# A factorised interaction kernel: ids of the first one-hot set ahead, late weights and diagonal factors by timed DMA, one product behind the last turn

## The diff under test

- The ids for the gathers go first on SyncE's queue (before: ScalarE's). The ids of the first set have a semaphore of their own and go on ScalarE's queue, behind the row numbers; those of the other sets are also waited for apart from their tables.
- VectorE makes all eight comparisons of the first set before it waits for the table, and those of the next set between the two subtractions of a set.
- The one-hot products of the second and third set go to `z_ps` instead of `f_ps`, and wait for fewer copies. Seven products whose result is not used stand ahead of the first set.
- The pair matrices of stages 11 to 15 are loaded when the fields of the stage four before are made (before: all at the start). The weights of the network are loaded behind the fields of stage 12.
- For stages 8 to 15 the diagonal factor is moved by a DMA from `e_pair` to `e_diag` instead of by ScalarE.
- One of the four products of the third chunk of the first layer stands behind the last turn.
- `PLAN` and the places of ScalarE's and GpSimd's work are laid anew.

```diff
 ONE_HOT_BUFS = 2
+ONE_HOTS_BETWEEN = 3
+FIRST_PRODUCTS = 7
...
 K_GROUPS = [(0, 6)] + [(l * (l - 1) // 2, l * (l + 1) // 2) for l in range(4, STAGES)]
+K_GROUP_FROM = 4
+K_AT_ONCE, K_AHEAD = 10, 4
+WEIGHTS_BEHIND = 12
+FACTORS_BY_DMA = 8
 GATHER_BUFS = 5
...
-PLAN = ("f", "fb", "fbb", "bfdbb", "bfbbb", "bbfbbb", "bbsfbbs", "bbdssfbbb", "bsbbbsfbb", "sbbsbsfbsb", "gsbbsfbbbbs",
-        "bsgbgsgbdfsbb", "bbgbssbbsbsfg", "gbsbbgsgsfbbbb", "bsbsbbbssggsfbg", "bgdbbbbbbsgsggss")
+PLAN = ("f", "fb", "fbb", "bfdbb", "bfbbb", "bbfbbb", "bsbfbbs", "bsdsbfbbb", "sbbbbsfbb", "sbsbssbfbb",
+        "sbsgbfgbbbb", "bsssdbgsbfbbs", "sgbsggbfbsbbb", "bgssbbsbfbsbbs", "gbbsgbgbbsggfbs", "bsbbbbgdbbsgsggs")
 QUARTERS = 4
-QUARTERS_BEFORE = (0, 0, 0, 0, 0, 0, 0, 1, 9, 21, 29, 38, 55, 71, 82, 101)
-CHUNKS_AFTER = ((9, 26), (14, 95))
-SHARED_AFTER = 109
-PIECES_BEFORE = (88, 88, 88, 96, 96, 104)
+QUARTERS_BEFORE = (0, 0, 0, 0, 0, 0, 0, 2, 10, 21, 30, 39, 56, 68, 85, 105)
+CHUNKS_AFTER = ((9, 27), (14, 99))
+SHARED_AFTER = 113
+PIECES_BEFORE = (88, 88, 96, 96, 104)
...
+        def factor_places(l):
+            at, of, to = diagonal(l % 4)
+            return e_diag[to * D:(to + 1) * D, at, :], e_pair[(1 - of) * D:(2 - of) * D, l, :]
         def buf_of(i):
             kind, n = place_of[i]
             return bufs[kind][n % BUFS[kind]]
+        def bank_of(l):
+            return z_ps if l in ONE_HOT_STAGES[1:] else f_ps
...
         def _(sp):
+            def load_small_ids(s):
+                sp.dma_start(ids_all[:, s, :],
+                             small_ids[s:s + 1, :].broadcast_to([P, 2 * B])).then_inc(small_ids_in[s], 16)
             def load_small(s):
-                sp.dma_start(ids_all[:, s, :], small_ids[s:s + 1, :].broadcast_to([P, 2 * B])).then_inc(small_in[s], 16)
                 for f in (0, 1):
...
-            for s in range(n_small):
+            def copy_factor(l):
+                if l >= FACTORS_BY_DMA:
+                    sp.wait_ge(mults_made, mults_by[order.index(("diagonal", l // 4 * 4 - 1))])
+                    to, of = factor_places(l)
+                    sp.dma_start(to, of).then_inc(e_diag_in, 16)
+            def load_weights():
+                sp.wait_ge(one_hots_used, n_small)
+                sp.dma_start(w1_sb, w1.rearrange("(c p) n -> p c n", p=P)).then_inc(weights_in, 16)
+                sp.dma_start(w2_sb, w2.rearrange("(c p) n -> p c n", p=P)).then_inc(weights_in, 16)
+                sp.dma_start(b1_sb[:], b1).then_inc(weights_in, 16)
+                sp.dma_start(early[:, rows_at:rows_at + 2 * H2], b2_w3.broadcast_to([P, 2 * H2])).then_inc(weights_in, 16)
+                sp.dma_start(z_rows[:, :, LAST_PAIRS:], dense.rearrange("p (t n) -> p t n", t=BT)).then_inc(dense_in, 16)
+            sp.dma_start(ids_sb[:].rearrange("p t f -> p (t f)"), ids).then_inc(ids_in, 16)
+            load_small(0)
+            for s in range(1, n_small):
+                load_small_ids(s)
                 load_small(s)
             load_k(0)
             sp.dma_start(k_diag[:].rearrange("p n m -> p (n m)"), k_diag_pairs).then_inc(k_diag_in, 16)
-            for g in range(1, len(K_GROUPS)):
-                load_k(g)
-            sp.wait_ge(one_hots_used, n_small)
-            sp.dma_start(w1_sb, w1.rearrange("(c p) n -> p c n", p=P)).then_inc(weights_in, 16)
-            sp.dma_start(w2_sb, w2.rearrange("(c p) n -> p c n", p=P)).then_inc(weights_in, 16)
-            sp.dma_start(b1_sb[:], b1).then_inc(weights_in, 16)
-            sp.dma_start(early[:, rows_at:rows_at + 2 * H2], b2_w3.broadcast_to([P, 2 * H2])).then_inc(weights_in, 16)
-            sp.dma_start(z_rows[:, :, LAST_PAIRS:], dense.rearrange("p (t n) -> p t n", t=BT)).then_inc(dense_in, 16)
+            for l in range(K_GROUP_FROM, STAGES):
+                if l > K_AT_ONCE:
+                    sp.wait_ge(e_made, l - K_AHEAD)
+                    copy_factor(l - K_AHEAD - 1)
+                load_k(1 + l - K_GROUP_FROM)
+            for l in range(STAGES - K_AHEAD - 1, STAGES):
+                sp.wait_ge(e_made, l + 1)
+                copy_factor(l)
+                if l == WEIGHTS_BEHIND:
+                    load_weights()
             sp.wait_ge(y_made, BT)
...
         def _(act):
-            act.dma_start(ids_sb[:].rearrange("p t f -> p (t f)"), ids).then_inc(ids_in, 16)
             act.dma_start(row_no[0:SMALL_P, :], row_numbers).then_inc(row_no_in, 16)
+            act.dma_start(ids_all[:, 0, :], small_ids[0:1, :].broadcast_to([P, 2 * B])).then_inc(small_ids_in[0], 16)
             def copy_rest(s):
...
             def copy_table(s):
-                act.wait_ge(small_in[s], 5 * 16)
+                act.wait_ge(small_in[s], 4 * 16)
                 nc.scalar.copy(slots[s][0:SMALL_P, :], small[0:SMALL_P, s, :]).then_inc(table_copied, 1)
...
                     act.wait_ge(fields_turned, gather_no[l] + 1)
-                nc.scalar.copy(e_pair[:, l, :], f_ps[:]).then_inc(e_made, 1)
-                act.wait_ge(e_made, l + 1)
-                if l >= 4:
-                    act.wait_ge(mults_made, mults_by[order.index(("diagonal", l // 4 * 4 - 1))])
-                at, of, to = diagonal(l % 4)
-                factor = slice((1 - of) * D, (2 - of) * D)
-                nc.scalar.copy(e_diag[to * D:(to + 1) * D, at, :], e_pair[factor, l, :]).then_inc(e_diag_made, 1)
+                nc.scalar.copy(e_pair[:, l, :], bank_of(l)[:]).then_inc(e_made, 1)
+                if l < FACTORS_BY_DMA:
+                    act.wait_ge(e_made, l + 1)
+                    if l >= 4:
+                        act.wait_ge(mults_made, mults_by[order.index(("diagonal", l // 4 * 4 - 1))])
+                    to, of = factor_places(l)
+                    nc.scalar.copy(to, of).then_inc(e_diag_made, 1)
                 if ONE_HOT_BUFS - 1 + l in range(ONE_HOT_BUFS, n_small):
...
-            def one_hots(s):
-                dve.wait_ge(small_in[s], 5 * 16)
+            def one_hots(s, cs):
+                dve.wait_ge(small_ids_in[s], 16)
                 if s == 0:
                     dve.wait_ge(row_no_in, 16)
                 if s >= ONE_HOT_BUFS:
                     dve.wait_ge(one_hots_used, s - ONE_HOT_BUFS + 1)
-                m = s % ONE_HOT_BUFS
+                for c in cs:
+                    nc.vector.tensor_scalar(one_hot[s % ONE_HOT_BUFS][0:SMALL_P, c, :], ids_all[0:SMALL_P, s, :],
+                                            row_no[0:SMALL_P, c:c + 1], None,
+                                            ALU.is_equal).then_inc(one_hots_made, 1)
+            def rest_part(s):
                 words = slots[s][0:SMALL_P, :]
-                def some(cs):
-                    for c in cs:
-                        nc.vector.tensor_scalar(one_hot[m][0:SMALL_P, c, :], ids_all[0:SMALL_P, s, :],
-                                                row_no[0:SMALL_P, c:c + 1], None,
-                                                ALU.is_equal).then_inc(one_hots_made, 1)
-                some(range(SMALL_C // 2))
                 dve.wait_ge(table_copied, s + 1)
                 nc.vector.tensor_tensor(words, words, upper(small[0:SMALL_P, s, :]), ALU.subtract).then_inc(rest_made, 1)
-                some(range(SMALL_C // 2, SMALL_C))
+            def low_part(s):
+                m, words = s % ONE_HOT_BUFS, slots[s][0:SMALL_P, :]
                 dve.wait_ge(rest_copied, s + 1)
...
                     l = step[1]
-                    dve.wait_ge(e_diag_made, l + 1)
+                    if l < FACTORS_BY_DMA:
+                        dve.wait_ge(e_diag_made, l + 1)
+                    else:
+                        dve.wait_ge(e_diag_in, 16 * (l + 1 - FACTORS_BY_DMA))
                     nc.vector.tensor_tensor(to, ps[:], e_diag[:].rearrange("p n b -> p (n b)"),
                                             ALU.mult).then_inc(mults_made, 1)
+            one_hots(0, range(SMALL_C))
             for s in range(n_small):
-                one_hots(s)
+                rest_part(s)
+                if s + 1 < n_small:
+                    one_hots(s + 1, range(ONE_HOTS_BETWEEN))
+                low_part(s)
+                if s + 1 < n_small:
+                    one_hots(s + 1, range(ONE_HOTS_BETWEEN, SMALL_C))
             for i in products:
...
                 s = one_hot_no[l]
-                pe.wait_ge(small_in[s], 5 * 16)
-                if l > 0:
-                    pe.wait_ge(e_made, l)
+                pe.wait_ge(small_in[s], 4 * 16)
+                if s > 1:
+                    pe.wait_ge(e_made, ONE_HOT_STAGES[s - 1] + 1)
                 m = s % ONE_HOT_BUFS
...
                             at = f * B + c * D
-                            last = nc.tensor.matmul(f_ps[f * D:(f + 1) * D, :], part[:, at:at + D],
+                            last = nc.tensor.matmul(bank_of(l)[f * D:(f + 1) * D, :], part[:, at:at + D],
                                                     one_hot[m][0:SMALL_P, c, f * B:(f + 1) * B],
...
```

(11 more changed lines are left out.)

## The computation

```python
e = jnp.stack([tbl_f[ids[:, f]] for f in range(32)], axis=1)   # 512 x 32 x 64
p, q = e[:, ROW], e[:, COL]                                     # all 496 pairs
z = jnp.sum(jnp.einsum('bpj,ipj->bpi', p, kernel) * q, axis=-1)
h = jnp.concatenate([z, dense_ctx], axis=1)                     # 512 x 512
h = jnp.maximum(h @ W_top1 + b_top1, 0.0)
h = jnp.maximum(h @ W_top2 + b_top2, 0.0)
y = h @ W_top3
```

## Where the time went without the edit

| | before |
|---|---|
| median of 3 runs | 218.86 us (218.62 to 219.27) |
| profiled execution | 219.06 us, span 217.3 us |
| TensorE matmul (PE) busy | 202.2 us (93%) |
| VectorE (DVE) busy | 165.1 us (76%) |
| ScalarE (ACT) busy | 152.1 us (70%) |
| GpSimd (POOL) busy | 155.0 us (71%) |
| ScalarE busy in each 25 us from 75 to 175 us | 24.9, 24.3, 24.5, 24.9 us |
| granted TensorE clock | 1.00 in every stretch |
| from a gather's issue to its landing | 2.3 us at least, 2.5 us median, 7.5 us at most |

### Profiler output for the unedited kernel

One profiled execution on the slowest core, in us unless ns is written; L12 is line 12 of the kernel. 1 busy time (PEld: TensorE's weight loads), 2 busy tenths in 40 slices (PEclk: granted clock), 3 DMA queues, 4 the chain that ended last, 5 costly groups with the idle time before them and its releaser, 6 DMA issues.

```text
span 217.3 us, 4366 instructions
## 1 busy us (share of the span) xinstructions
PE 202.2 (93%) x1276; PEld 97.9 (45%) x1276; DVE 165.1 (76%) x172; ACT 152.1 (70%) x1069; POOL 155.0 (71%) x223
## 2 busy tenths in 40 slices
PE   0388899999999999999999999999999999999894
PEld 0134463333345344446346354645336533654373
DVE  1499347776978997898998988989898978880043
ACT  2135413202097999999999899999999994699410
POOL 1777777777877777777778887887888888685000
PEclk9999999999999999999999999999999999999999
DMA  5999999711111111111111001101100000000000
GB/s 147 247 305 384 398 393 369 214 25 25 28 32 24 28 28 27 29 27 24 33 26 27 0 2 25 28 2 23 28 2 0 5 2 0 3 0 0 2 0 0
DMA packets 8960, 16.08 MB, mean 74 GB/s; under 512 B 3067, under 2 KB 3707, under 8 KB 8937
## 3 DMA queue, kind: packets, MB, share of 16 engines
q1 hardware_dynamic: 5334, 12.32, 17.2%
q0 software_dynamic: 3328, 3.41, 7.4%
q10 hardware_dynamic: 274, 0.07, 0.2%
HBM read 15.80 MB, written 0.00 MB: 73 GB/s over the span
## 4 chain that ended last, share of the span: by engine, by line
PE 92%; DMA 3%; DVE 2%; issue 1%; SPq 1%; ACT 1%; DVEq 0%
PE slot L645 31%; PE slot L654 21%; PE z_ps L676 16%; PE f_ps L614 8%; PE slot L695 7%; PE f_ps L632 4%; PE slot L740 3%; DMA early<-tbl 3%; PE slot L661 2%; DVE early L529 1%; DVE slot L535 1%; SPq L359 0%; ACT early L503 0%; ACT e_pair L476 0%; PE f_ps L706 0%
## 5 line engine op out<-in xcount | busy, mean ns | idle before, releaser
L566 DVE TENSOR_TENSOR prod<-slot,e_pair 128x1024 f32<-128x1024 f32 x72 | 84.6, 1216 | 14.5 <-PE slot L645 14.4
L466 ACT ACTIVATE prod<-prod 128x64 f32<-128x64 f32 x352 | 84.2, 240 | 14.0 <-DVE prod L561 13.9
L645 PE MATMUL slot<-e_pair,k_sb 64*128 64x512 f32 x288 | 72.3, 612 | 0.0
L466 ACT ACTIVATION_READ_ACCUMULATOR prod<-prod 128x1 f32 x352 | 65.8, 187 | 0.0
L427 POOL TENSOR_TENSOR k_sb<-k_sb 128x512 f32<-128x512 f32 (+4 forms) x80 | 48.5, 606 | 6.5 <-DVE k_sb L561 1.5
L404 POOL DMA_INDIRECT gathered<-tbl,ids_sb x40 | 38.5, 963 | 15.9 <-issue 11.3
L654 PE MATMUL slot<-k_sb,e_pair 64*128 64x256 f32 x384 | 48.7, 386 | 0.2 <-issue 0.2
L654 PEld LDWEIGHTS slot<-k_sb,e_pair 64*128 64x128 f32 x384 | 35.7, 186 | 22.0 <-DVE prod L566 10.5
L466 ACT ACTIVATE early<-early 128x64 f32<-128x64 f32 x160 | 38.3, 240 | 1.2 <-DVE early L561 1.2
L645 PEld LDWEIGHTS slot<-e_pair,k_sb 64*128 64x128 f32 x288 | 25.0, 186 | 29.7 <-DVE prod L566 14.2
L404 POOL DMA_INDIRECT kept<-tbl,ids_sb x32 | 31.3, 979 | 9.8 <-issue 9.8
(11 more groups left out here) (50 smaller groups left out, 121.7 us busy)
## 6 DMA issues: line engine op xcount, KB each, us to landing
early<-tbl SPq DMA_DIRECT2D x6, 240.0 KB
early<-w SPq DMA_DIRECT2D x1, 1024.0 KB, 7.0
k_sb<-k_pairs SPq DMA_DIRECT2D x1, 960.0 KB, 22.1
k_sb<-k_pairs SPq DMA_DIRECT2D x1, 896.0 KB, 22.0
k_sb<-k_pairs SPq DMA_DIRECT2D x1, 832.0 KB, 20.1
early<-small_ids SPq DMA_DIRECT2D x3, 256.0 KB
k_sb<-k_pairs SPq DMA_DIRECT2D x2, 384.0 KB, 10.3
k_sb<-k_pairs SPq DMA_DIRECT2D x1, 768.0 KB, 18.7
```

The costliest lines, as they stand in the source:

```text
L466: last = nc.scalar.activation(rows[:, c, j, p, :], rows[:, c, j, p, :], ACT.Copy, accum_out=wide_rows(l, g, 2 * q + j, c, p)[:, 0:1])
L566: nc.vector.tensor_tensor(to.rearrange("p (f b) -> p f b", f=2), ps[:].rearrange("p (f b) -> p f b", f=2), other, ALU.mult).then_inc(mults ...
L645: last = nc.tensor.matmul(ps[:, f * B:(f + 1) * B], k_sb[rows, n, :], e_pair[rows, l, :], start=True, stop=True)
```

## Timing with the edit

Run time went down by 1.6%.

The changed kernel takes 215.43 us (median of 4 runs, 215.29 to 215.51), the kernel before in the same comparison 218.93 us: a ratio of 0.984, 95% interval 0.982 to 0.986. The profiled executions took 219.06 and 215.29 us, with spans of 217.3 and 213.5 us.

The account below looks back on a forecast made before the run. The prediction took the gather chain up to stage 8's turn to limit what the faster TensorE front gains. Gains of 2.2 + 0.8 + 0.5 = 3.5 us gave 215.4 us, between 213.6 and 217.3 us.

Parts of the forecast that it names:

- The three sets end about 5 us sooner, and most of that will not reach the end: One-hot front on TensorE: three sets end about 5 us sooner, but TensorE would stand waiting for gathers at stage 8.
- The ids first are worth 2.2 us: Start of GpSimd's gather chain: ids first on their queue, first gather near 3.6 us instead of 5.82 us, gaining 2.2 us.
- The moved product gives 0.8 us: Behind the last turn: the moved product fills TensorE's 0.77 us idle time during ScalarE's copy, gaining 0.8 us.
- ScalarE's relief gives 0.5 us through fewer stalls: Stages 8 to 15: eight factor copies of 0.62 us leave ScalarE, full from 75 to 190 us; fewer buffer stalls gain 0.5 us.
- The late loads cost nothing: Weight loads moved later, into mid-kernel: they have stages of slack and cost nothing.
- The slower path that the prediction named: Gathers up to stage 8: ids no earlier, pieces landing in 4.9 us beside weight loads, 220.5 us; chance of slower 0.05.

## Looking back

### Why the prediction was right

**Main cause.** The kernel had two chains that reached the turn of stage 8 together, at 69.28 us: TensorE's work from the one-hot front on, and GpSimd's 48 gathers, 1.25 us apart (1.3 us on average, as some take longer at the start), whose last piece was issued at 66.78 us. The change shortened both, and the shorter gain counts: the gathers begin 2.94 us sooner (2.88 instead of 5.82 us) and the turn of stage 8 comes 3.07 us sooner. Either chain alone gave little or nothing. With the gathers held back until 6.93 us and everything else as changed, the kernel took 219.26 us, no better than the 218.65 us before; had they started at 5.82 us as before, an estimate from the same runs is 218.2 us. With only the ids moved first in the old kernel it took 218.02 us, though its gathers ran 3.40 us ahead at stage 8 (the two parts were not run together without the rest of the change). The changed kernel takes 215.43 us.

**"The three sets end about 5 us sooner, and most of that will not reach the end."** Right in kind, and how much of it is lost depends on the execution. Against the kernel before, TensorE's lead at the turn of stage 5 was 3.8 us in the profile of the changed kernel and 5.3 us in that of the same kernel with only the moved product put back, and both turned stage 6 at the same moment (45.84 and 45.77 us), when its rows had landed. The second stood 1.80 us for them, the first 0.40 us. The prediction also read the weight load that starts as the last piece of stage 8 lands as a wait for it. That was hardly one: its idle time there was 0.38 us before, and 0.33 us in the old kernel with the ids first, where the last rows had been requested 4.71 us earlier and were there. The landing held TensorE up by 0.05 us at most; the conclusion, that a faster TensorE would have to stand there, holds all the same.

**"The ids first are worth 2.2 us."** Right in mechanism, too small in size. The ids landed at 2.61 us (issue at 0.74 us and 1.87 us of transfer), where I had put the first gather near 3.6 us; it began at 2.88 us. The term is 3.07 us at the turn of stage 8 in the two profiles. By the medians it is 2.6 to 2.9 us (218.65 or 218.93 us before, less 215.43 us and less the 0.63 us of the moved product); the rest lies within the scatter of the kernel before, whose executions took 218.2 to 219.5 us. The Trainium skill, page "DMA: Bandwidth & Descriptors", section "Anatomy of one DMA — SWDGE (gpsimd) path", fits a DMA issued by GpSimd as 2.0 us and its bytes at 436 KB/us; for a piece of 32 KB that is an estimate of 2.1 us. The traces have 2.4 to 2.5 us from issue to turn, 0.3 to 0.4 us more, and the measured number is the one used above. What paces the chain is not that time but the 1.25 us between two issues.

**"The moved product gives 0.8 us."** Right. The idle 0.77 us in front of the last eight matmuls is gone. With the product put back the kernel took 216.06 us, 0.63 us more, and the 0.77 us of waiting behind the last turn came back.

**"ScalarE's relief gives 0.5 us through fewer stalls."** This step failed, in an instructive way. From the turn of stage 8 to the last turn the kernel before takes 133.23 us and the changed one 132.50 us, 0.73 us less. The moved product alone explains that: put back, it lengthened this stretch to 133.36 us, by 0.86 us. Nothing is left for the relief. The old order of products with all factors copied by ScalarE, in the new kernel, took 215.45 us, the same as the changed kernel. With the factors given back to ScalarE but the new order kept it took 216.75 us, 1.3 us more: the new order spends what the relief saves. The prediction counted a reduction of ScalarE's work as a gain because ScalarE was busy 97% of the time or more in those stages, though TensorE had no idle time there that was put down to ScalarE. My reading of the changed kernel's profile was no better: from ScalarE ending some 2.6 us ahead of the last turn I expected no loss from giving the copies back to it. Slack at the end says nothing about the stages in which ScalarE is full.

**"The late loads cost nothing."** Right, and they bring nothing either: with all pair matrices loaded at the start the kernel took 215.23 us. The slower path that the prediction named did not come about either: the ids landed earlier, and the median piece of stages 4 to 7 landed 2.5 us after its issue, where the kernel before had 4.9 us.

**The sum.** Predicted 2.2 + 0.8 + 0.5 = 3.5 us, measured 3.5 us by the medians and 3.8 us by the profiled executions, made of 3.07 and 0.73 us. Two errors, the ids' term 0.4 to 0.9 us too small and the relief's 0.5 us too large, partly or wholly cancelled; that the sum came out to a tenth of a microsecond is luck.

**Left open.** What each part of the new front is worth (the seven products ahead, the comparisons ahead of the table, the second bank) was not tried one by one. With the front as it is, TensorE was level with the gathers in one profile and up to 2 us ahead in others, so parts of it may be worth nothing in this kernel.

### What to carry to other kernels

When two chains meet at the same instant, the trace shows only one as critical. Write down when each input landed and when it was used: here the rows of stage 8 landed at the instant of its turn. The length of a weight load's idle time does not tell (0.38 us with the rows landing just then, 0.33 us with them there already); what ended it, and whether the matmul itself stands idle, does. A gain on one chain is worth at most the slack of the other, unless both are shortened. A busy share near 100% on a helper engine is no gain waiting to be taken; ask whether the engine that sets the time ever waits for it, and whether a new order of work has already spent the relief.

### What the runs showed of the hardware

- TensorE's clock in the front differed between executions of kernels with the same front. After an idle 1.78 us each, the 32 matmuls of the first set took 5.33 us in the changed kernel, where the granted clock of 10 to 15 us was 0.69, and 3.65 us with the moved product put back, where it was 1.00. Columns of the two rows: stretch and its length, then busy time and count of PE, PEld, DVE, ACT and POOL, the granted clock, DMA share and GB/s.

```profile
10.00:15.00 5.00, 3.57 (x20) 1.66 (x22) 5.00 (x11) 1.93 (x2) 4.09 (x4) 0.69 1.05 288
```

```profile
10.00:15.00 5.00, 3.66 (x34) 1.97 (x36) 5.00 (x11) 1.93 (x2) 4.08 (x4) 1.00 1.05 311
```

  A mean between half and full speed is a change between the levels of 1.2 and 2.4 GHz within the stretch: microsecond by microsecond, the changed kernel reads 0.50 from 12 to 15 us and 1.00 from 16 us on.

```profile
12.00:13.00 1.00, 1.00 (x8) 0.40 (x6) 1.00 (x2) 0.30 (x1) 0.69 (x2) 0.50 1.08 270
```

  The 32 matmuls took 5.33 us in three of the six profiles with this front and 3.65 us in the other three. It cost 1.5 us in the front and nothing at the end, as the gathers were later still. The Trainium skill, page "TensorE: Matmul & The Clock Gate", section "Part 1: The HAM clock gate (the "warmup" mystery)", says that the slower level is the default, that activity releases it, and that the same kernel meets the change at different points from run to run. These profiles agree with the last; the first two they do not show, as the granted clock reads 1.00 from the start.
- The granted clock can read 1.00 where TensorE runs at the pace of the slower level. In the kernel before it reads 1.00 throughout, yet from 13.13 to 16.97 us the pairs of one-hot weight loads are 0.43 us apart, as in the changed kernel where the clock reads 0.50, and a later set's 48 matmuls take 5.37 us, 0.22 us a pair. So part of the 7.25 us of the first set before was the clock's, though the profile's clock row does not say so.

```profile
15.69 0.18 PEld L614 LDWEIGHTS f_ps<-early 125*64 125x64 bf16 x2 [0.25 <-issue]
16.12 0.18 PEld L614 LDWEIGHTS f_ps<-early 125*64 125x64 bf16 x2 [0.25 <-issue]
...
16.97 1.22 PEld L614 LDWEIGHTS f_ps<-early 125*64 125x64 bf16 x12 [0.25 <-issue]
```

- A GpSimd gather of 128 rows takes 0.94 us and there are 0.30 us to the next; from 27 us on all take 0.94 to 0.96 us, in the kernel with loads in mid-kernel too. Under the first transfers some took 1.1 to 1.6 us. Loading 4 MB more beside them (all pair matrices at the start) did not slow the chain: 63.79 against 63.70 us at its 48th.
- Putting a 64 KB load first on the queue of the big transfers (the ids on SyncE's queue) let it land 1.87 us after its issue, instead of 4.8 us first on ScalarE's queue with a 256 KB broadcast first on SyncE's.
